# Query/key weights ahead of x in a fused norm, masked projection and mixture kernel: new hold points and a new split of the row statistics

### What does this kernel compute?

```python
xn = _layernorm(x, axis=-1)                       # over 4096 columns, no affine part
# masked projection: 32 x 32 blocks of the weight are on where the mask's block has a one
out_a = einsum('bsk,nk->bsn', xn, W_attn * block_on) + bias
# ffn: dense weight plus eight rank-16 adapters, mixed by a softmax of q.k per token
result = einsum('bsi,oi->bso', xn, W) + b
q, k   = xn @ Wq.T, xn @ Wk.T                     # [.., 8, 32] each
w      = softmax(sum_d(q * k) / sqrt(32))         # 8 weights per token
h      = einsum('bsi,eri->bser', xn, A)
combined = einsum('bse,bser,eor->bso', w, h, Bm)
return x + out_a + result + combined
```

### Which lines change?

Pieces 1 to 4 of wqk are issued once x 3 has landed, instead of x 5; x 8 waits until piece 4 has landed and x 12 until piece 7 (before: x 10 for piece 3, x 12 for piece 5, x 22 for piece 6). ScalarE takes the statistics of one piece in place of two in tiles 0, 4, 5, 8 and 13, VectorE the others; in tile 5 GpSimd normalises two pieces instead of three. IN_FRONT and INSIDE say per tile how many of the next tile's statistics ScalarE does ahead of a tile's first small operation and ahead of its normalising. TURN_FIRST says in which tiles VectorE transposes the tile before ahead of the statistics. STAIR, JOINED_BEFORE and WARM_BEFORE change, tile 1's join goes ahead of the first product, wh is issued behind tile 7 and one part of h moves from behind tile 12 to behind tile 14.

```diff
--- before.py
+++ after.py
@@ -36,14 +36,21 @@
 
 
 MASKS_BEHIND = [0, 0, 0, 0, 0, 0, 0, 0, 0, 1, 1, 2, 2, 1, 1, 0]
-HELD_BACK = {10: 3, 12: 5, 22: 6}
+HELD_BACK = {8: 4, 12: 7}
 SUMS_IN = [0, 0, 0, 0, 0, 0, 0, 0, 0, 0, 1, 1, 2, 2, 1, 1]
-ON_POOL = [2, 3, 2, 3, 3, 3, 3, 3, 3, 3, 3, 2, 3, 3, 3, 2]
-ON_ACT = [2, 2, 2, 2, 2, 2, 2, 2, 2, 1, 2, 2, 2, 2, 2, 1]
-STAIR = [(0, 0, 4), (1, 0, 4), (0, 4, 5), (1, 4, 5), (0, 5, 6), (1, 5, 6), (0, 6, 7), (1, 6, 7), (0, 7, 8), (1, 7, 8), (2, 0, 8), (3, 0, 8)]
-JOINED_BEFORE = {(0, 0): [0], (0, 1): [1], (0, 7): [2], (2, 4): [3], (3, 1): [4], (4, 2): [5], (4, 7): [6], (5, 5): [7], (6, 5): [8], (7, 4): [9], (8, 5): [10], (9, 4): [11], (10, 3): [12], (11, 5): [13], (12, 5): [14], (13, 7): [15]}
-WARM_BEFORE = {(0, 7): 12, (2, 0): 12, (3, 0): 12, (4, 7): 12}
-H_PARTS_BEHIND = [0, 0, 0, 0, 0, 0, 0, 0, 2, 2, 1, 1, 1, 1, 0, 0]
+ON_POOL = [2, 3, 2, 3, 3, 2, 3, 3, 3, 3, 3, 2, 3, 3, 3, 2]
+ON_ACT = [1, 2, 2, 2, 1, 1, 2, 2, 1, 1, 2, 2, 2, 1, 2, 1]
+STAIR = [(0, 0, 4), (1, 0, 4), (0, 4, 5), (1, 4, 5), (0, 5, 6), (1, 5, 6), (1, 6, 7), (0, 6, 7), (0, 7, 8), (2, 0, 8), (1, 7, 8), (3, 0, 8)]
+JOINED_BEFORE = {(0, 0): [0, 1], (1, 6): [2], (2, 4): [3], (3, 0): [4], (3, 7): [5], (4, 5): [6], (5, 5): [7], (6, 5): [8], (7, 6): [9], (8, 7): [10], (9, 4): [11], (10, 4): [12], (11, 5): [13], (12, 5): [14], (13, 7): [15]}
+WARM_BEFORE = {(0, 7): 12, (3, 0): 12, (4, 7): 8, (6, 4): 8}
+IN_FRONT = [1, 0, 0, 0, 0, 1, 0, 0, 0, 1, 1, 1, 0, 1, 0]
+INSIDE = [1, 0, 0, 0, 1, 1, 1, 0, 1, 1, 1, 1, 1, 2, 1]
+TURN_FIRST = [0, 1, 1, 1, 0, 0, 0, 0, 0, 0, 0, 0, 0, 0, 0, 0]
+QK_SPLIT = 5
+QK_WAIT = [0, 3, 0, 0, 0, 0, 0, 0]
+WH_BEHIND = 7
+H_OUT_BEHIND = (11, 15)
+H_PARTS_BEHIND = [0, 0, 0, 0, 0, 0, 0, 0, 2, 2, 1, 1, 0, 1, 1, 0]
 Q_STEP = [5, 6, 7, 8, 9, 9, 10, 11, 12, 13, 14]
 V_STEP = [6, 7, 8, 9, 10, 11, 12, 13, 14, 15]
 
@@ -377,13 +384,13 @@
             def bmt_load(c):
                 g.dma_start(bmt_c(c), BmT_d[c]).then_inc(S["bt%d" % (c % 2)], 16)
 
-            qk_load(0)
-            g.wait_ge(S["st%d" % SLOT["x", 5]], 16)
-            squares(0)
-            for i in range(1, 5):
-                qk_load(i)
-            normalise(0)
-            for i in range(5, 8):
+            for i in range(8):
+                if i == 1:
+                    squares(0)
+                if i == QK_SPLIT:
+                    normalise(0)
+                if QK_WAIT[i]:
+                    g.wait_ge(S["st%d" % SLOT["x", QK_WAIT[i]]], 16)
                 qk_load(i)
             m = 0
             for r in range(1, NT):
@@ -392,7 +399,7 @@
                     halve_mask(m)
                     m += 1
                 normalise(r)
-                if r == 6:
+                if r == WH_BEHIND:
                     for i in range(0, 2):
                         wh_load(i)
             g.wait_ge(S["c_ld"], 48)
@@ -457,23 +464,24 @@
             a.activation(sd_t, qm_sb.ap()[:, 0:4], AF.Sqrt, bias=0.0, scale=1.0)\
                 .then_inc(S["a_sq"], 1)
             own_stats(0, range(ON_ACT[0]))
-            own_stats(1, (0,))
             for r in range(NT):
+                if r + 1 < NT:
+                    own_stats(r + 1, range(IN_FRONT[r]))
                 a.wait_ge(S["p_m"], r + 1)
                 a.activation(m2s, pairs2(st_ps(r))[:, 0, :], AF.Square).then_inc(S["a_m2"], 1)
                 a.wait_ge(S["v_var"], r + 1)
                 a.activation(sd_t, var_t, AF.Sqrt, bias=0.0, scale=1.0).then_inc(S["a_sq"], 1)
-                if r >= 4 and r + 1 < NT:
-                    own_stats(r + 1, (0,))
+                if r + 1 < NT:
+                    own_stats(r + 1, range(IN_FRONT[r], INSIDE[r]))
                 for ti in range(len(Q_STEP)):
                     if Q_STEP[ti] == r:
                         scores_q(ti)
                 normalise(r)
                 if r + 1 < NT:
-                    own_stats(r + 1, range(0 if 0 < r < 4 else 1, ON_ACT[r + 1]))
-                if r == 11:
+                    own_stats(r + 1, range(INSIDE[r], ON_ACT[r + 1]))
+                if r == H_OUT_BEHIND[0]:
                     h_out(0)
-                if r == 15:
+                if r == H_OUT_BEHIND[1]:
                     h_out(1)
 
             def res_load(j):
@@ -626,10 +634,10 @@
 
             m = 0
             for r in range(NT):
-                if 1 <= r <= 3:
+                if r and TURN_FIRST[r]:
                     turn(r - 1)
                 moments(r)
-                if r > 3:
+                if r and not TURN_FIRST[r]:
                     turn(r - 1)
                 for ti in range(len(V_STEP)):
                     if V_STEP[ti] == r:
@@ -700,7 +708,7 @@
                         t.wait_ge(S["v_post"], ti - 4)
                 if piece == 4:
                     t.wait_ge(S["v_x"], 4 * ti + 4)
-                if ti == 0:
+                if ti <= 1:
                     t.wait_ge(S["qw%d" % piece], 16)
                 for b in range(4 * piece, 4 * piece + 4):
                     mm = t.matmul(bank(ti % 5), xn[:, ti, b, :], wqk[:, b, :],
```

### What does the profiler show before the change?

One profiled execution on the slowest core, in us unless ns is written; L12 is line 12 of the kernel. 1 busy time (PEld: TensorE's weight loads), 2 busy tenths in 40 slices (PEclk: granted clock), 3 DMA queues, 4 the chain that ended last, 5 costly groups with the idle time before them and its releaser, 6 DMA issues.

```text
span 1120.9 us, 14704 instructions; the slowest of 8 cores (1118.0 to 1120.9 us)
## 1 busy us (share of the span) xinstructions
PE 1073.8 (96%) x4976; PEld 488.7 (44%) x4976; DVE 659.5 (59%) x781; ACT 111.3 (10%) x196; POOL 95.6 (9%) x115
## 2 busy tenths in 40 slices
PE   0788999999999999999999999999999999999998
PEld 0343444444444444444444444444444444444443
DVE  2368777766666666666666666666555555444111
ACT  4377761000000000000000000000000000000000
POOL 2246771000000000000000000000000000000000
PEclk9889999999999999999999999999999999999999
DMA  8999777989999999999999999999999998675211
GB/s 234 230 335 285 261 231 219 294 279 326 333 312 326 324 325 311 327 322 317 316 327 321 319 320 322 315 320 317 324 310 296 292 304 271 218 225 184 75 38 38
DMA packets 104618, 309.43 MB, mean 276 GB/s; under 512 B 12000, under 2 KB 13152, under 8 KB 104544
## 3 DMA queue, kind: packets, MB, share of 16 engines
q1 hardware_dynamic: 64944, 235.01, 65.3%
q10 hardware_dynamic: 37008, 67.19, 18.4%
q0 software_dynamic: 2592, 6.29, 3.5%
HBM read 281.18 MB, written 33.55 MB: 281 GB/s over the span
## 4 chain that ended last, share of the span: by engine, by line
PE 91%; DMA 4%; issue 1%; POOL 1%; DVE 1%; ACT 1%; SPq 0%; DVEq 0%; ACTq 0%; POOLq 0%
PE PS L758 79%; PE PS L706 7%; PE PS L772 2%; PE PS L724 2%; DMA STG<-xs 1%; DMA XN<-xs 1%; DMA WR<-wqk 1%; POOL R L363 1%; DVE XN L543 1%; SPq L317 0%; PE PS L692 0%; ACT R L437 0%; ACT WH L423 0%; PE PS L735 0%; ACT WH L427 0%
## 5 line engine op out<-in xcount | busy, mean ns | idle before, releaser
L758 PE MATMUL PS<-XN,WR 128*128 128x512 bf16 x4096 | 904.8, 379 | 0.0
L758 PEld LDWEIGHTS PS<-XN,WR 128*128 128x128 bf16 x4096 | 400.7, 98 | 481.2
L584 DVE TENSOR_TENSOR STG<-STG,BME 128x1024 f32<-128x1024 f32 x127 | 155.2, 1222 | 94.4 <-DMA STG<-wa 93.6
L600 DVE TENSOR_TENSOR WR<-STG 128x1024 bf16<-128x1024 f32 x126 | 154.3, 1225 | 79.9 <-DMA STG<-wf 71.7
L568 DVE TENSOR_REDUCE MS<-STG 128x32 bf16<-128x1024 int32 (+1 forms) x122 | 146.2, 1201 | 18.6 <-DMA STG<-mask 16.9
L706 PE MATMUL PS<-WR,XN 128*128 128x512 bf16 x512 | 125.2, 403 | 13.7 <-DVE XN L543 12.6
L617 DVE SCALAR_TENSOR_TENSOR R<-PS,BIAS,R 128x512 f32<-128x512 f32 x70 | 52.3, 747 | 100.8 <-PE PS L772 100.8
L617 DVE SCALAR_TENSOR_TENSOR XR<-PS,BIAS,XR 128x512 f32<-128x512 f32 x58 | 43.3, 747 | 84.8 <-PE PS L772 84.8
L706 PEld LDWEIGHTS PS<-WR,XN 128*128 128x128 bf16 x512 | 52.3, 105 | 78.8 <-issue 30.3
L378 POOL DMA_DIRECT2D R<-BmT x8 | 4.3, 538 | 709.1 <-PE PS L772 678.7
L543 DVE STREAM_TRANSPOSE XN<-R 128x512 f32<-128x512 f32 x64 | 40.7, 684 | 15.9 <-POOL R L363 8.4
(11 more groups left out here) (66 smaller groups left out, 231.5 us busy)
## 6 DMA issues: line engine op xcount, KB each, us to landing
STG<-wa SPq DMA_DIRECT2D x127, 512.0 KB, 9.1
STG<-wf SPq DMA_DIRECT2D x126, 512.0 KB, 10.7
STG<-mask SPq DMA_DIRECT2D x122, 512.0 KB, 11.0
R<-xr ACTq DMA_DIRECT2D x70, 256.0 KB, 8.8
out<-R ACTq DMA_DIRECT2D x70, 256.0 KB, 7.5
XN<-xs SPq DMA_DIRECT2D x32, 512.0 KB, 15.7
XR<-xr ACTq DMA_DIRECT2D x58, 256.0 KB, 9.0
out<-XR ACTq DMA_DIRECT2D x58, 256.0 KB, 7.6
```

Source lines behind the costliest of these rows:

```text
L584: v.tensor_tensor(w4, w4, bass.AP(blk_on.tensor, blk_on.offset, [list(blk_on.ap[0]), [1, 32], [0, 32]]), op=ALU.mult).then_inc(S["v_mul"], 1)
L600: v.tensor_tensor(WR.ap()[:, (u % RING) * 1024:(u % RING + 1) * 1024], stage(("w", u)), stage(("W", u)), op=ALU.add)\
L758: mm = t.matmul(out_bank(j).rearrange("p (t k) -> p t k", t=4), WR.ap()[:, at:at + 128], xn[:, 4 * g:4 * g + 4, 8 * v + b, :], start=(v == ...
```

### How fast was the old version?

| what | value |
|---|---|
| time, median of 3 | 1122.12 us (1122.06 to 1122.24) |
| the profiled execution's own time | 1122.4 us |
| span of the profiled core | 1120.9 us (cores 1118.0 to 1120.9) |
| PE busy | 1073.8 us, 96% |
| DVE / ACT / POOL busy | 659.5 / 111.3 / 95.6 us |
| L758, the main matmuls | x4096, 904.8 us busy, 0.0 us idle before |
| L706, queries and keys | x512, 125.2 us busy, 13.7 us idle before |
| L692, the joins of the statistics | x32, 5.8 us busy, 29.5 us idle before |
| granted clock of the 8 cores | 0.992 to 0.996 |

### What happened to the run time?

About level: a run takes 0.28% less time than it did.

The changed kernel takes 1118.44 us (median of 13 runs; 1117.69 to 1122.64) against 1122.11 us. The ratio is 0.9972, 95% interval 0.9965 to 0.9979: 0.3% faster, 3.7 us by the medians. Times here are medians over all runs of a kernel, while the ratios leave out the few runs in which the cores of one die ran at a lower clock.

What follows compares the result with a forecast made beforehand. TensorE sets the end, so only the moment at which the main products begin can move. From 1122.1 us, 4 gained in the statistics and 1 lost in front gave 1119.1 us, range 1113.5 to 1125.

Steps and rivals of the forecast that it cites:

- What bounds: Whole kernel: TensorE never stands once the main products begin, so the change can only move that moment, within the first 125 us.
- The front: Loads up to tile 2's first product (57.47 before): weights a few us earlier, x 11 and that product about 1 us later.
- The statistics: Joins of tiles 3 to 10, 59.4 us apart: 16.2 us lost in waits, warming and slow matmuls; estimated gain 4 us.
- a quarter of it: Share of the 16.2 us that fewer ScalarE pieces, its work put ahead and later joins should remove: 4 us.
- what was gained stays: Behind tile 10 TensorE has a backlog, so the gain made before it is kept.
- The way to 1126 us: x 8 to 11 share engines with pieces 5 to 7; x 11 and later tiles come 4 us later, split recovers nothing.

### Why was the prediction right in its total, and which of its terms were not?

The forecast was 1119.1 us and a kernel faster by over 0.2%; measured were 1118.44 us, 3.7 us less than before. The main cause of the gain is TensorE's new order of joins and warming matmuls together with the new split of the statistics: without the new holds these took the kernel to 1116.16 us, 6.1 us below the kernel before. TensorE's order alone was worth 3.5 us (1118.80), the split alone 2.1 us (1120.20). The new holds give part of it back: alone they cost 1.6 us (1123.87 against 1122.30), and taken out of the change they give 2.3 us. The three single parts add up to -4.0 us, close to the -3.7 of the whole.

- **What bounds.** The prediction said that only the moment at which the main products begin can move. It holds: on every core of both profiled executions the rest takes 918.0 to 918.3 us, and the main products begin at 201.3 us before and 196.5 after in the mean of the cores.
- **The front, forecast as a loss of 1 us.** The mechanism was right, the size too small. Counting as lost what TensorE needs beyond 0.2158 us for each query/key or h matmul (mean of the cores), 2.6 us more are lost up to the join of tile 3, of which 1.8 go with the new holds (0.8 are there without them). Held behind query/key piece 4, x 11 lands at 50.3 us in place of 48.6 (mean of the cores), and tile 2's statistics are joined at 52.9 in place of 51.2. Undoing the hold of x alone, with the weights still issued early, brought this join back to 51.1 us and the time to 1116.96 us. The weights did come a few us earlier, as forecast: piece 1 at 25.4 us in place of 28.0, piece 7 at 47.0 in place of 50.6. They buy nothing: TensorE waited 1.1 us for them before on the profiled core, and what it wins on tiles 0 and 1 it stands longer for tile 2's x. With the new holds alone it stood 6.1 us in front of that join in place of 1.5 (mean of the cores), and 10.28 us on the profiled core of the whole change. It is the hold of x that brought them forward: with it undone and the weights issued just as early, piece 1 lands at 28.0 us again and x 11 at 48.5. What the queue of x leaves free the weights take, and the other way round. The Trainium skill, "DMA: Bandwidth & Descriptors", "Issuing engines are not separate DMA queues", says that DMAs started by different engines end on the same 16 DMA engines and interleave. These landing times agree with it.
- **The statistics, forecast as 4 us out of 16.2 lost.** The stretch was the right one and the loss was sized well (17.0 us by the mean of the cores), but the step "a quarter of it" was too small: 7.1 us of the 17.0 went. The waits of TensorE fell by 5.1 us (9.05 to 3.99), what its query/key matmuls take beyond the full pace by 2.7 (3.55 to 0.89), and the warming matmuls took 0.6 more. The prediction had also named no price for each part. The runs show that TensorE's order took 4.0 of the 17.0 us and the split 2.0, with the old holds both together 6.7.
- **The lower clock in it.** Before, 32 matmuls behind a wait of 2.93 us at tile 7's join took 8.75 us where 32 take 7.07 at full pace, in a stretch with a granted clock of 0.68, between the two levels of 1.2 and 2.4 GHz. So a wait there costs more than its own length. With the new order that join has no wait and the matmuls behind it run at full pace, but those behind a wait of 2.34 us at tile 6's join are slow with that order alone. On the two levels the Trainium skill, "TensorE: Matmul & The Clock Gate", "Wait — 56ns, not 53.3ns?", gives 426.7 ns from start to start for 512 columns at the low level and 215.7 ns at the high one. The trace agrees: 36 matmuls take 7.77 us, 216 ns each, and the eight behind the wait of 10.28 us take from 54.66 to 58.03 us, 421 ns each, at a granted clock of 0.50.
- **Behind tile 10, "what was gained stays".** True of the mean: 2.0 us are lost from there to the main products before and 1.7 after. On one core it was not: there the join of tile 15 waited 2.66 us, with a piece of x that took 9.86 us in its chain of waits.
- **The term that was missing.** The metric is the slowest of eight cores, and the prediction reckoned with one. In the timed runs the mean span of the cores fell by 4.5 us (1119.0 to 1114.5), that of the slowest by 3.3 (1120.7 to 1117.4): the cores lie further apart, the slowest 2.9 us above the mean in place of 1.7, which takes 1.2 us of the gain. In the profiled execution the cores part in front: on three of them x 11 is first worked on at 48.8 to 49.3 us and the main products begin at 193.2 to 193.6, on the other five at 50.9 to 51.8 and at 196.2 to 203.0. What spreads them stays open: the distance of the slowest to the mean is 2.0 us with the old holds and 2.7 with the hold of x alone undone (4 and 5 runs), and 1.8 us with the new holds on the kernel before.

So the total was met partly by luck, as misses of both signs cancelled: the gain was 3.1 us larger than forecast and 0.3 us more came behind tile 10, while the front lost 1.6 us more and the missing term took 1.2. The way to 1126 us that the prediction named as the strongest, x 11 coming 4 us late, happened with 1.7 us; its own price lay outside the stated range, which ended at 1125.

### What carries over to other kernels?

When two loads share full DMA engines, first ask which of them the critical engine really waits for: here, bringing forward the one that it hardly waited for only delayed the other. In a pipeline of small dependent steps, look at where the critical engine's own order makes it stand, and count behind each wait the slower matmuls as well; moving single joins gave about half of what their waits had cost to the next ones, so the places are better moved together. And with a metric of the slowest core, read the start of the last stage on all cores, not on one.

### What did the runs show that was not expected?

- Alone, splitting the statistics and reordering TensorE gave 2.1 and 3.5 us, together (with the old holds) 6.1 us: the parts add up and a little more, though both act on the same waits. In the mean span of the cores it is 1.8 and 3.3 us alone and 6.3 together.
- Of the 1.7 us that later joins of tiles 9 and 10 took away, 0.9 us came back within two tiles. The rest, 0.8 us, is near the 0.7 us by which the mean span of the cores fell.
- Issuing the weights 1.4 us earlier (18.3 us in place of 19.7) did not make them land earlier; holding back x did.
- The low clock returned behind waits of little more than 2 us: eight matmuls behind one of 2.17 us took 2.80 us on core 4, from 87.14, where eight at full pace take 1.9 (the 7.93 us of 36, less 28 at 0.216).
